# Low parts on TensorE and ScalarE, token norms on GpSimd, and another order of the setup in a WKV and mixture-of-experts kernel

## The edit

Four things are done. In the setup, ScalarE copies the turned constants out of PSUM, GpSimd multiplies the four decay masks, and VectorE's statistics of tiles 8 and 9 move behind the scans of unit 0. The second norm of tiles 0 to 8 moves from ScalarE to GpSimd, which had it for tiles 9 to 15, and the small product for its shift goes away; GpSimd does the norm ahead of the denominator. For tiles 0 to 5 TensorE subtracts the high part from the turned tile in PSUM (four fp16 matmuls with a scaled negative identity), and ScalarE copies the rest out as the low part; VectorE keeps tiles 6 to 15. For that the four transpositions of `turn_x` are matmuls of which the first has the start flag.

```diff
 
         assert LAG_TURN_Y >= LAG_RATIO + CT - 1
         STEPS = TILES + LAG_LOGIT
-        ACT_NORMS = TILES - LAG_NORM + 1
+        ACT_LOWS = 6
+
+        def wait_low(eng, count):
+
+            if count > 0:
+                eng.wait_ge(xl_act, min(count, ACT_LOWS))
+            if count > ACT_LOWS:
+                eng.wait_ge(xl_dve, count - ACT_LOWS)
 
         def wait_x2n(eng, t):
-            if t < ACT_NORMS:
-                eng.wait_ge(x2n_act, t + 1)
-            else:
-                eng.wait_ge(x2n_pool, t - ACT_NORMS + 1)
+            eng.wait_ge(x2n_pool, t + 1)
 
         def y_bank(t):
...
                 nc.gpsimd.tensor_scalar(x2n[:, t % 2, :], xa[:, t, :], nm[:, t:t + 1], rs2[:, t:t + 1],
                                         ALU.add, ALU.mult).then_inc(x2n_pool, 1)
 
-            def second_shift(t):
-                pool.wait_ge(rs2_ready, t + 1)
-                nc.gpsimd.tensor_tensor(nmr2[:, t:t + 1], nm[:, t:t + 1], rs2[:, t:t + 1],
-                                        ALU.mult).then_inc(nmr2_ready, 1)
-
             def first_norm(t):
                 g, j = divmod(t, GB)
                 pool.wait_ge(nmr_ready, g + 1)
...
 
             for t in (1, 3):
                 first_norm(t)
+            pool.wait_ge(c_pool, 5)
+            pool.wait_ge(c_dcol, 1)
+            for j in range(CT):
+                nc.gpsimd.tensor_scalar(decay[:, j, :], mask[:, :], dcol[:, j:j + 1], None, ALU.mult).then_inc(c_decay, 1)
 
             pool.wait_ge(c_g3, 1)
             nc.gpsimd.tensor_copy(g3[:, :, 0, :], gT[:, :, :]).then_inc(c_g3, 1)
...
 
                 if n == 0:
                     pool.wait_ge(num_done, TILES)
-                    pool.wait_ge(xl_ready, TILES // 2)
+                    wait_low(pool, TILES // 2)
                 wait(pool, xf_ready, n - (n in (1, 4)))
                 out, plus, minus, op = form_sum(0, n)
                 nc.gpsimd.tensor_tensor(out, plus, minus, op).then_inc(xf_ready, 1)
...
             for s in range(STEPS):
                 if at(s, LAG_RATIO) is not None:
                     ratio(at(s, LAG_RATIO))
+                if at(s, LAG_NORM) is not None:
+                    second_norm(at(s, LAG_NORM))
+                if at(s, LAG_NORM) is not None and TILES - 6 <= at(s, LAG_NORM) < TILES - 2:
+                    token_form(at(s, LAG_NORM) - (TILES - 6))
                 if at(s, LAG_STATES) is not None:
                     denominator(at(s, LAG_STATES))
-                t = at(s, LAG_RESIDUAL)
-                if t is not None and t < ACT_NORMS:
-                    second_shift(t)
-                t = at(s, LAG_NORM)
-                if t is not None and t >= ACT_NORMS:
-                    second_norm(t)
-                if t is not None and TILES - 6 <= t < TILES - 2:
-                    token_form(t - (TILES - 6))
             for n in range(4, 7):
                 token_form(n)
...
                     nc.scalar.activation(rs2[:, t:t + 1], lnv2[:, t:t + 1], ACT.Exp,
                                          scale=-0.5).then_inc(rs2_ready, 1)
 
-            def second_norm(t):
-                act.wait_ge(nmr2_ready, t + 1)
-                wait(act, x2T_ready, t - 1)
-                nc.scalar.activation(x2n[:, t % 2, :], xa[:, t, :], ACT.Identity,
-                                     scale=rs2[:, t:t + 1], bias=nmr2[:, t:t + 1]).then_inc(x2n_act, 1)
+            def low(t):
+                act.wait_ge(rest_ready, t + 1)
+                nc.scalar.activation(xl[:, :, t * P:(t + 1) * P], psX[t % 2].rearrange("p (k n) -> p k n", k=CT),
+                                     ACT.Copy, scale=X_SCALE).then_inc(xl_act, 1)
 
             def high(t):
                 act.wait_ge(x2T_ready, t + 1)
                 nc.scalar.activation(xh[:, :, t * P:(t + 1) * P], psX[t % 2].rearrange("p (k n) -> p k n", k=CT),
                                      ACT.Copy, scale=X_SCALE).then_inc(xh_ready, 1)
 
-            first_rstd(0)
-
+            act.wait_ge(c_rowsT, 1)
+            nc.scalar.activation(cols[:, :], psM[:, 0:2 * CT], ACT.Copy).then_inc(c_cols, 1)
             act.wait_ge(c_cols, 1)
             nc.scalar.activation(edec[:, :], cols[:, 0:CT], ACT.Exp).then_inc(c_edec, 1)
-            first_norm(0)
             act.wait_ge(c_edec, 1)
             nc.scalar.activation(dcol[:, :], edec[:, :], ACT.Exp, scale=-1.0).then_inc(c_dcol, 1)
+            nc.scalar.activation(identh[:, :], ident[:, :], ACT.Copy).then_inc(c_idh, 1)
+            nc.scalar.activation(nidenth[:, :], ident[:, :], ACT.Copy, scale=-1.0).then_inc(c_idh, 1)
+            nc.scalar.activation(nidentx[:, :], ident[:, :], ACT.Copy, scale=-1.0 / X_SCALE).then_inc(c_idx, 1)
+            first_rstd(0)
+            first_norm(0)
             first_norm(2)
+            act.wait_ge(c_gateT, 1)
+            nc.scalar.activation(gT[:, :, :], psM[:, 64:64 + CT * E].rearrange("p (k e) -> p k e", k=CT),
+                                 ACT.Copy).then_inc(c_g3, 1)
+            nc.scalar.activation(b1T[:, :, :].rearrange("p e f -> p (e f)"), psM[:, 128:256],
+                                 ACT.Copy).then_inc(c_ready, 1)
             act.wait_ge(c_bonus, 5)
             nc.scalar.activation(ebonus[:, :], bonus[:, :], ACT.Exp).then_inc(c_bonus, 1)
             first_rstd(1)
-            nc.scalar.activation(identh[:, :], ident[:, :], ACT.Copy).then_inc(c_idh, 1)
-            nc.scalar.activation(nidenth[:, :], ident[:, :], ACT.Copy, scale=-1.0).then_inc(c_idh, 1)
             for s in range(STEPS):
                 if at(s, LAG_HIGH) is not None and not (at(s, LAG_RESIDUAL) is not None
                                                         and at(s, LAG_RESIDUAL) > TILES - 6):
                     high(at(s, LAG_HIGH))
                 if at(s, 0) is not None:
                     keys(at(s, 0))
-                t = at(s, LAG_NORM)
-                if t is not None and t < ACT_NORMS:
-                    second_norm(t)
+                if at(s, LAG_LOW) is not None and at(s, LAG_LOW) < ACT_LOWS:
+                    low(at(s, LAG_LOW))
                 g, j = s // GB + 1, s % GB
                 if g < NG:
                     first_norm(g * GB + j)
...
 
                 j = u % CT
                 dve.wait_ge(v_used, 2 * u + 2)
+                if u < CT:
+                    dve.wait_ge(c_decay, u + 1)
                 product = psV[j % 2].rearrange("p (b n) -> p b n", n=T)
                 for b in range(RB):
                     nc.vector.tensor_tensor_scan(sv[:, j, b * SEG + 1:(b + 1) * SEG],
...
                 dve.wait_ge(xh_ready, t + 1)
                 nc.vector.scalar_tensor_tensor(xl[:, :, t * P:(t + 1) * P],
                                                psX[t % 2].rearrange("p (k n) -> p k n", k=CT), X_SCALE,
-                                               xh[:, :, t * P:(t + 1) * P], ALU.mult, ALU.subtract).then_inc(xl_ready, 1)
+                                               xh[:, :, t * P:(t + 1) * P], ALU.mult, ALU.subtract).then_inc(xl_dve, 1)
 
             def logit(t):
                 dve.wait_ge(lg_mm, t + 1)
                 nc.vector.tensor_reduce(logits[:, t, :], psM[:, 0:3 * E].rearrange("p (s e) -> p e s", s=3), AX_X,
                                         ALU.add).then_inc(lg_done, 1)
 
-            for t in range(GB):
+            for t in range(2):
                 dve.wait_ge(d_x0[t], 16)
                 statistics(t)
-            for t in range(GB):
-                aggregate(t)
-
-            dve.wait_ge(c_rowsT, 1)
-            nc.vector.tensor_copy(cols[:, :], psM[:, 0:2 * CT]).then_inc(c_cols, 1)
-            minus_mean(0)
             dve.wait_ge(c_cols, 1)
             nc.vector.tensor_scalar(bonus[:, :], cols[:, CT:2 * CT], U_MAX, -U_MAX, ALU.min, ALU.max).then_inc(c_bonus, 1)
             dve.wait_ge(c_bonus, 1)
...
             dve.wait_ge(c_bonus, 3)
             nc.vector.tensor_scalar(minus_c[:, :], shift[:, :], -1.0, None, ALU.mult).then_inc(c_bonus, 1)
             nc.vector.tensor_tensor(u_minus_c[:, :], bonus[:, :], shift[:, :], ALU.subtract).then_inc(c_bonus, 1)
+            for t in range(2, GB):
+                dve.wait_ge(d_x0[t], 16)
+                statistics(t)
+            for t in range(GB):
+                aggregate(t)
+            minus_mean(0)
 
             dve.wait_ge(d_x[0], 16)
             for t in range(GB, 2 * GB):
                 statistics(t)
             for t in range(GB, 2 * GB):
                 aggregate(t)
-
+            minus_mean(1)
             dve.wait_ge(c_pool, 6 + E)
-            dve.wait_ge(c_dcol, 1)
-            for j in range(CT):
-                if j == 1:
-                    minus_mean(1)
-                nc.vector.tensor_scalar(decay[:, j, :], mask[:, :], dcol[:, j:j + 1], None, ALU.mult).then_inc(c_dve, 1)
-
-            dve.wait_ge(c_gateT, 1)
-            nc.vector.tensor_copy(gT[:, :, :], psM[:, 64:64 + CT * E].rearrange("p (k e) -> p k e", k=CT)).then_inc(c_g3, 1)
```

(35 more changed lines are left out.)

## The computation

```python
x = x + wkv(layernorm(x), ctx)      # (8, 256, 512); B = 8, T = 256, C = 512
x = x + moe(layernorm(x))

def wkv(k, v):                      # a scan over t, each channel and batch by itself
    w = -exp(time_decay); u = time_first
    step: ww = u + k_t; q = max(pp, ww)
          y_t = (exp(pp - q) * aa + exp(ww - q) * v_t) / (exp(pp - q) * bb + exp(ww - q))
          q2 = max(pp + w, k_t)
          aa = exp(pp + w - q2) * aa + exp(k_t - q2) * v_t
          bb = exp(pp + w - q2) * bb + exp(k_t - q2);  pp = q2

def moe(x):                         # E = 8 experts, DFF = 2048, top 2 for all tokens together
    logits = x @ gate_w.T
    sel = top_k(logits.sum(axis=0), 2)
    rw = softmax(logits[:, sel], axis=1)
    h = gelu(x @ w1[sel] + b1[sel]);  y = h @ w2[sel] + b2[sel]
    return sum_k rw_k * y_k
```

## Where the time went without the edit

| | before |
|---|---|
| median of the timed runs | 758.12 us |
| profiled execution | 758.23 us |
| its span | 756.4 us |
| TensorE busy | 700.0 us (93%) |
| VectorE busy | 499.6 us (66%) |
| ScalarE busy | 389.8 us (52%) |
| GpSimd busy | 94.6 us (12%) |

### Its profile

One profiled execution on the slowest core, in us unless ns is written; L12 is line 12 of the kernel. 1 busy time (PEld: TensorE's weight loads), 2 busy tenths in 40 slices (PEclk: granted clock), 3 DMA queues, 4 the chain that ended last, 5 costly groups with the idle time before them and its releaser, 6 DMA issues.

```text
span 756.4 us, 9770 instructions
## 1 busy us (share of the span) xinstructions
PE 700.0 (93%) x3362; PEld 340.9 (45%) x3362; DVE 499.6 (66%) x840; ACT 389.8 (52%) x632; POOL 94.6 (12%) x109
## 2 busy tenths in 40 slices
PE   3466479999999999999999999999999999999998
PEld 2355364444444444444444444444444444444443
DVE  6999966997855765566557655665576556444443
ACT  5679867835546543654454436544554356433430
POOL 2455480202000200020002000110002000000000
PEclk9557769999999999999999999999999999999999
DMA  9300005201100300030003000200011000000112
GB/s 320 128 1 0 1 1 178 73 1 57 56 0 1 112 0 1 2 111 1 1 1 111 1 1 0 82 31 0 0 55 55 0 0 0 1 0 1 56 69 98
DMA packets 17108, 30.44 MB, mean 40 GB/s; under 512 B 800, under 2 KB 2984, under 8 KB 17072
## 3 DMA queue, kind: packets, MB, share of 16 engines
q1 hardware_dynamic: 16896, 29.89, 11.4%
q10 hardware_dynamic: 176, 0.09, 0.0%
HBM read 25.78 MB, written 4.19 MB: 40 GB/s over the span
## 4 chain that ended last, share of the span: by engine, by line
PE 85%; DVE 7%; ACT 3%; issue 2%; DMA 1%; POOL 0%; SPq 0%; DVEq 0%; POOLq 0%; ACTq 0%
PE ps L1560 15%; PE ps L1559 15%; PE ps L1558 15%; PE ps L1584 11%; PE ps L1588 11%; PE ps L1586 11%; DVE arena_t L912 2%; DMA xa<-in_x_dram 1%; PE ps L1499 1%; PE ps L1500 1%; PE ps L1501 1%; DVE arena_t L922 1%; DVE ps L904 1%; DVE bn L877 1%; DVE xa L929 0%
## 5 line engine op out<-in xcount | busy, mean ns | idle before, releaser
L1558 PE MATMUL ps<-arena_y,arena_v 128*128 128x512 f16 x512 | 194.0, 379 | 0.0
L1559 PE MATMUL ps<-arena_y,arena_v 128*128 128x512 f16 x512 | 194.0, 379 | 0.0
L1560 PE MATMUL ps<-arena_y,arena_v 128*128 128x512 f16 x512 | 194.0, 379 | 0.0
L1297 DVE SCALAR_TENSOR_TENSOR arena_v<-arena_t,scale,arena_v 128x512 f16<-128x512 f32 x112 | 86.3, 770 | 118.1 <-ACT arena_v L818 118.1
L1246 DVE SCALAR_TENSOR_TENSOR xa<-ps,rwd,xa 128x512 f32<-128x512 f32 x128 | 95.7, 748 | 66.5 <-PE ps L1560 66.0
L814 ACT ACTIVATE arena_t<-arena_t,bias,gsc 128x512 f32<-128x512 f32 x84 | 67.9, 808 | 100.5 <-DVE arena_t L1333 53.1
L818 ACT ACTIVATE arena_v<-arena_t,scale 128x512 f16<-128x512 f32 x112 | 80.8, 722 | 5.0
L1558 PEld LDWEIGHTS ps<-arena_y,arena_v 128*128 128x128 f16 x512 | 50.1, 98 | 60.8 <-DVE arena_v L1212 0.3
L1560 PEld LDWEIGHTS ps<-arena_y,arena_v 128*128 128x128 f16 x512 | 50.1, 98 | 60.4
L1559 PEld LDWEIGHTS ps<-arena_y,arena_v 128*128 128x128 f16 x512 | 50.1, 98 | 60.2
L578 POOL TENSOR_TENSOR arena_s<-stage 128x512 f32<-128x512 f32 x7 | 8.9, 1268 | 372.8 <-DMA stage<-in_L_ffn_w_dram 341.4
(11 more groups left out here) (218 smaller groups left out, 1127.5 us busy)
## 6 DMA issues: line engine op xcount, KB each, us to landing
stage<-in_L_ffn_w_dram SPq DMA_DIRECT2D x15, 1024.0 KB, 5.1
arena_v<-in_ctx_dram SPq DMA_DIRECT2D x4, 1024.0 KB, 14.0
out_dram<-xa SPq DMA_DIRECT2D x16, 256.0 KB, 2.0
xa<-in_x_dram SPq DMA_DIRECT2D x3, 1024.0 KB, 11.8
xa<-in_x_dram SPq DMA_DIRECT2D x4, 256.0 KB, 3.8
stage<-in_L_ffn_w_dram SPq DMA_DIRECT2D x4, 256.0 KB, 3.4
b2b<-in_L_ffn_b_dram SPq DMA_DIRECT2D x2, 256.0 KB, 6.4
b1rows<-in_L_ffn_b_dram ACTq DMA_DIRECT2D x1, 64.0 KB
```

The source lines that it names most:

```text
L1297: nc.vector.scalar_tensor_tensor(hl[:, n, f, :], g32[:, slot, :], scale[:, par, HID:HID + 1], hh[:, n, f, :], ALU.mult, ALU.subtract).then ...
L1558: nc.tensor.matmul(psB[t], hid_h, w2h[:, par, f, :], start=(f == 0), stop=False)
L1559: nc.tensor.matmul(psB[t], hid_h, w2l[:, par, f, :], start=False, stop=False)
L1560: last = nc.tensor.matmul(psB[t], hid_l, w2h[:, par, f, :], start=False, stop=(f == FT - 1))
```

## Expected

VectorE, with ScalarE as full from about 50 to 66 us, was taken to bound the recurrence, and TensorE the time after 112 us. The sum was 758.1 - 3.2 (steps) - 1.4 (setup) = 753.5 us; predicted 753.6, range 751.2 to 756.2.

## Timing with the edit

Faster: a run takes 0.57% less time than it did.

The changed kernel takes 753.93 us (median of 6 runs, 752.92 to 754.95) beside 758.23 us for the kernel before (6 runs): a ratio of 0.9943, 95% interval 0.9933 to 0.9953, or 4.3 us less.

A forecast was written before the change was run, and what follows sets the result against it.

The forecast's parts named there:

- the steps of the recurrence: Recurrence, about 15 to 94 us: 0.6 us back in four to five steps, 0.2 us in the rest, about 3.2 us.
- the steps of units 11 to 14: Late recurrence: with the low part off VectorE, about 4.45 us each in place of 5.03 us.
- steps 8 to 11: Recurrence, about 50 to 66 us: ScalarE as full as VectorE, one ScalarE step 5.06 us, average step about 4.85 us.
- steps 8 and 9: Recurrence, units 7 and 8: follow VectorE at about 4.45 us, against about 4.85 us on average before.
- steps 10 and 11: Recurrence, units 9 and 10: about 4.85 us each, as a first norm stays on ScalarE.
- the setup's term: Setup: first scan 3.0 us earlier, at about 13.9 us; two statistics return about 1.5 us, so about 1.4 us stays.
- the stretch up to the feed-forward part: From 94 to 112 us: keeps its chain and moves as a whole.
- The way to the slower side: Recurrence: low-part loop holds ScalarE up about 1 us in nine steps, TensorE longer at low clock; about 760.5 us, slower 0.04.

## Afterwards

### Why the prediction was right, and where its steps were not

Forecast were 753.6 us (751.2 to 756.2), as 3.2 us from the steps of the recurrence and 1.4 us from the setup (from 758.1 us that makes 753.5 us); measured were 753.93 us, 4.3 us less than before. In what follows a step is the time from one numerator of VectorE (the last instruction of a unit, a channel block of four token tiles) to the next. The traces show 3.01 us from the steps and 1.73 us from the setup, 4.75 us at VectorE's last numerator and 4.61 us at the first matmul of the feed-forward part.

**The main cause: VectorE's order bounds the steps of the recurrence, and six low parts left it.** A step with a low part on VectorE took 4.94 us, or 5.03 us where the router's small sum stands in it too; without the low part it took 4.47 and 4.56 us. With all low parts back on VectorE, and the norms still on GpSimd, the steps were 4.93 to 5.03 us again and the kernel took 756.33 us. With three in place of six, units 9 and 10 stayed at 4.47 us, units 12 to 14 went back to 5.02 us, and the kernel took 755.04 us. The forecast sized the low part by its 0.59 us on the chain; each step shrank by 0.47 us. Without a low part between them the scan starts 0.73 us after VectorE's product that it reads, with one the low part starts 0.61 us after it (both in the kernel before), so 0.12 us of the low part only filled a wait. The forecast for the steps of units 11 to 14 was 2.3 us, the traces show 2.08 us, of which 0.22 us is a wait of the kernel before that went.

**That ScalarE was as full as VectorE in steps 8 to 11 and held them: wrong as a bound.** The forecast gave steps 8 and 9 (units 7 and 8) a gain of 0.4 us each from the norm's leaving and steps 10 and 11 (units 9 and 10) almost none. Measured were no gain in steps 8 and 9 (5.18 and 4.47 us in both traces) and 0.46 to 0.47 us in each of steps 10 and 11. ScalarE was full in the kernel before, and slower than VectorE. It began the square of a tile's deviations (L637) 0.94 us after VectorE's mean for it (L934), and three steps later 2.33 us after:

```profile
50.23 0.15 DVE L934 TENSOR_SCALAR nm<-sm 128x1 f32<-128x1 f32 x1
...
51.17 0.71 ACT L637 ACTIVATE arena_s<-xa,nm 128x512 f32<-128x512 f32 x1
...
64.11 0.15 DVE L934 TENSOR_SCALAR nm<-sm 128x1 f32<-128x1 f32 x1
...
66.44 0.73 ACT L637 ACTIVATE arena_s<-xa,nm 128x512 f32<-128x512 f32 x1
```

Those 1.4 us of lateness reached VectorE only as the 0.2 us wait of unit 11, and the first norms on ScalarE ended there. ScalarE has room to be late: its exponential for unit 9 ended at 54.3 us, and VectorE first read it at 59.1 us. In the changed kernel one such step of ScalarE took 4.83 us (58.83 to 63.66 us), as forecast, beside VectorE's 4.47 to 4.56 us, and VectorE did not wait. The two errors, 0.8 us too much and 0.93 us too little, nearly cancelled, which is why 3.2 us was close to 3.01 us: that closeness is luck.

**That ScalarE could take the low parts once the norms were gone: right, and the norms had to go.** With the norms back on ScalarE and the low parts there as well, VectorE waited 2.03 us for one turned tile (of which the lower clock is 0.9 us by estimate), its long scan took 1.45 to 1.49 us in place of 1.20 us in three steps beside a product of GpSimd that ScalarE had held up, the gain of the steps shrank from 3.01 to 0.08 us, and the kernel took 756.73 us. The norms' move alone gives next to nothing: with all low parts back on VectorE the lead grew by 0.23 us from unit 8 on, all of it in unit 11, where VectorE no longer waited.

**That the first scans would start at about 13.9 us and the two statistics come back behind them: right in time (13.76 us, and 3.12 us of lead cut to 1.73 us), but the size of the setup's term was 0.3 us short in this trace and its reason was incomplete.** The 1.73 us hang on when a load lands. Counted from the start of tile 4's statistics, for which VectorE waited on the load, unit 1 comes 1.30 us sooner than before (13.11 and 14.41 us), and the other 0.43 us is that start. It came up to 0.6 us later in other runs, and with all low parts on VectorE the lead at unit 1 was 1.08 us. So 1.4 us lies within what one kernel's setup does from run to run. What released unit 0 was ScalarE's first exponential (12.96 us and 0.67 us long), the end of a chain that starts with the load of tile 4; V's transposition was done by 13.55 us. And the forecast took the put-off statistics for a trade of places. They are what makes the setup pay: with only them back in place VectorE waited 1.97 us for the load of tile 8, unit 1 stood 0.37 us ahead of before (none, counted from tile 4's load), and the kernel took 755.47 us. With only the decay products back on VectorE unit 1 came 0.59 us later, counted from the landing of tile 4's load, and the kernel took 754.63 us, which the times do not tell from the changed kernel's.

**That the stretch up to the feed-forward part moves as a whole: right.** From VectorE's last numerator to the first matmul of the feed-forward part it took 18.49 us before and 18.63 us after.

**The way to the slower side did not come.** The forecast's rival was a loop of high part, subtraction, low part and next turn that holds ScalarE up 1 us per step. In the changed kernel VectorE waited for no other engine from unit 0's scans to the last numerator, ScalarE waited for a turned tile in three steps (0.62, 0.94 and 0.73 us) and never for the subtraction, and the transpositions of the normed tiles waited at most 1.24 us, for GpSimd's norm.

**What the forecast's sum left out: TensorE's clock.** In the step of unit 11 TensorE waits for ScalarE's last first norm and then turns K and a tile of tokens. At the higher clock (0.66 and 0.60 us for the two sets of four) VectorE did not wait and the step took 4.56 us; at the lower one (1.11 and 1.06 us) it waited 0.53 us, and the step took 5.19 us, in the run with the setup of before and likewise with three low parts. In both of these ScalarE's norm was also about 0.5 us late against VectorE, after a longer wait for an earlier turned tile. With the decay products on VectorE the turns took as long (1.12 and 1.06 us), the norm was not late, and the step took 4.73 us. So the slow turns of that step alone cost 0.17 us in that trace. The changed kernel's trace is at the higher clock there. Its feed-forward part also began with less time at the lower clock: matmuls of 128x512 went from 0.43 to 0.22 us apart at 109.9 us, 3.0 us after the first, and before at 116.1 us, 4.6 us after the first. The span shrank by 5.3 us (756.4 to 751.1) in these two traces, but the medians by 4.3 us, and the six times of the changed kernel lie 2.0 us apart. How much of that spread is the clock alone was not measured.

### What to carry to other kernels

Where two engines both read as full in a pipeline, ask which of them the other waits for. An engine that is overloaded for a few steps can fall behind by over 1 us and cost nothing, as long as its results are made steps ahead of their use. Move work off the one that sets the steps, and see that the receiving engine is relieved at the same time: here its lateness came back as one wait of 2 us and, through a third engine, as longer scans. In a setup, an early consumer of a late load blocks all that stands behind it in the engine's order: putting it off can be worth more than the work taken away.

### What the runs showed of the hardware that was not expected

- The same load landed at different times: the statistics of tile 4, where VectorE stood waiting for them, began at 9.64 to 10.33 us in six traces with the new setup. Leads of the setup have to be counted from there.
- GpSimd's decay products took 1.58 us each (128x514, one scalar operation), its norms 0.76 us (128x512, two scalar operations), and VectorE's decay products 0.42 us apart. No run separates the reasons.
- GpSimd and VectorE stretch each other's instructions. GpSimd's subtraction of two 128x32 operands took 1.06 us beside VectorE's scan and 0.24 us the next time; VectorE's product of 128x4 took 0.16 us in the setup and 0.78 us beside GpSimd's 128x512 sums. The two lines, from the timelines of the changed kernel:

```profile
16.04 1.06 POOL L545 TENSOR_TENSOR gres<-gT,g 128x32 f32<-128x32 f32 x1
...
27.93 0.78 DVE L890 SCALAR_TENSOR_TENSOR nmr<-mv,rstd 128x4 f32<-128x4 f32 x1
```

  The Trainium skill, SBUF — State Buffer, section "Who interferes with whom", says that the two engines share a pair of SBUF ports as an exclusive lock, and that an instruction of VectorE with two inputs in SBUF contends with one of GpSimd that reads SBUF; these two lines agree. So do the long scans, whose two inputs are both in SBUF: with the norms back on ScalarE three of them took 1.45 to 1.49 us beside GpSimd's 128x512 product, which overlapped each by 0.4 us, and 1.20 to 1.21 us elsewhere. The nine norms that GpSimd took on did not lengthen the changed kernel's steps: 4.56 us is 5.03 us less the 0.47 us of the low part.
- From 20 to 40 us TensorE's granted clock is recorded as 1.00 in the changed kernel's trace and as 0.50 to 0.52 in that of before, but the instructions took the same time in both: four transpositions 1.06 to 1.12 us, as at the lower clock elsewhere (0.60 to 0.66 us at the higher). The first line is of the changed kernel, the second of the kernel before:

```profile
23.62 1.12 PE L1388 MATMUL ps<-ident,arena_v 128*128 128x128 f32 x4 [3.88 <-DVE arena_t L929]
...
25.35 1.12 PE L1385 MATMUL ps<-ident,arena_v 128*128 128x128 f32 x4 [2.48 <-DVE arena_t L922]
```

  With the setup of before the clock is likewise recorded as 1.00 from 50 to 55 us, where four transpositions took 1.06 us. So the recorded clock of a stretch has to be held against the durations in it, and what the clock is worth in that stretch stays open. The Trainium skill, TensorE: Matmul & The Clock Gate, section "What's actually happening", says that the array runs at half rate unless activity has released it; the durations in this stretch, where TensorE was 3.8 to 4.4 us busy in each 10, agree with the half rate.
